# A state-space front with the last quarter's two left products added once, seven rows on GpSimd and totals in PSUM

### What is the reference?

```python
# x: coefficients (16, 128, 64, 2); one s4d kernel per batch item, then attention and FFN
dt = exp(log_dt);  A = -exp(inv_A_real) + 1j*A_imag;  dtA = A * dt[:, None]
Cc = B * C * (exp(dtA) - 1.0) / A
V = exp(dtA[:, :, None] * arange(1024))
h = 2.0 * einsum('chn,hnl->chl', Cc, V).real              # (16, 128, 1024)
h = h + attention(layernorm(h), wq, wk, wv, wo)           # 32 heads, 8 kv heads, 128 wide, rope, causal
h = h + x1 @ W.T + bias + sum_e coeffs*scales * (x1 @ A_e.T) @ Bf_e.T     # x1 = layernorm(h)
```

### What was edited?

The second left product of the last quarter goes to PSUM (`pair1`) and is added to the first, so that `result` of chunks 6 and 7 runs one matmul for each step rather than two. GpSimd makes rows 0 to 6 and VectorE row 7, whose magnitude stays in PSUM. The totals are reduced into PSUM and copied once to 32 columns; `spread_means` becomes four small matmuls with a constant table `groups`. The factor 2 moves from the reciprocal into the doubled identity, and the small e products move from GpSimd to VectorE, with cosines written as 1 - 2 sin^2. Late picks use other PSUM banks. `minus` is made on ScalarE. Filler matmuls (`fill`) stand between the jobs of TensorE. The order of work on each engine shifts accordingly. The attention and all that follows is as before.

```diff
@@ -40,7 +40,7 @@
...
 NG = SEQ // S4
-HEAD_COLS = NQ + 3 + 2 * NSTATE + S4
+HEAD_COLS = NQ + 3 + 2 * NSTATE
 
...
@@ -50,16 +50,16 @@
...
 QPARTS, LEFTS = 2, 4
-LEFT_COUNT = (2, 4, 6, 8)
+LEFT_COUNT = (2, 4, 6, 9)
+SUMMED = (3,)
 NMAG = 4
-PICK_BANKS = (0, 0, 0, 1, 0, 1, 0, 1)
-POOL_ROWS = (1, 2, 3, 4, 5, 7)
-PSUM_ROW = 6
+PICK_BANKS = (0, 0, 0, 0, 1, 2, 3, 0)
+POOL_ROWS = (0, 1, 2, 3, 4, 5, 6)
 JOB_PAIRS = (0, 1, 2, 0, 1, 2, 0, 1, 3, 2, 0, 1, 2, 0, 1)
...
 EARLY_SPLITS = 2
-WARM = (12,)
+WARM = (12, 3, 3, 7, 1, 4, 5, 4)
 GAP = 5824 + 1024
...
@@ -158,13 +158,13 @@
...
     plus, minus = sb("plus", [P, STEP_COLS], F32R), sb("minus", [P, STEP_COLS], F32R)
-    magic = sb("magic", [P, P + NG], F32R)
+    magic = sb("magic", [P, P], F32R)
     turns, rates = sb("turns", [P, NQ, 2, N], F32R), sb("rates", [P, NQ, 2, N], F32R)
...
     terms = sb("terms", [P, 3, BPC, N])
-    total, total_by = sb("total", [P, BPC]), sb("total_by", [P, S4, BPC, NA])
+    groups, total_by = sb("groups", [P, S4, NG]), sb("total_by", [P, BPC, NA])
     neg_means = sb("neg_means", [P, NG])
...
@@ -173,7 +173,7 @@
...
         decays, freqs, bre_bim = ss("decays", [P, NQ + 1, N]), ss("freqs", [P, NQ + 1, N]), ss("bre_bim", [P, 2, N])
-        steps_words = ss("steps", [P, (STEP_COLS + P + NG) // 2])
+        steps_words = ss("steps", [P, (STEP_COLS + P) // 2])
         steps = steps_words[:].bitcast(BF16)
...
@@ -190,32 +190,32 @@
...
         weights = ss("weights", [P, 2, BPC, N])
-        negative = ss("negative", [P, P])
+        twice = ss("twice", [P, 2, P])
 
...
     turn_ps, means_ps = pair_ps[3][:, 1, :], pair_ps[3][:, 0, CG * NP:CG * NP + NG]
+    total_ps = pair_ps[3][:, 0, CG * NP + NG:CG * NP + NG + BPC]
     result_ps = [pair_ps[3][:, 0, :], pair_ps[2][:, 1, :]]
-    pick_ps = [pair_ps[2][:, 0, :], pair_ps[3][:, 1, :]]
-    in_head, in_decays, in_freqs, in_b, in_steps, in_ident, in_coef = (
-        sem(f"in_{x}") for x in ("head", "decays", "freqs", "b", "steps", "ident", "coef"))
+    pick_ps = [pair_ps[2][:, 0, :], pair_ps[3][:, 1, :], pair_ps[1][:, 0, :], pair_ps[1][:, 1, :]]
+    in_head, in_decays, in_freqs, in_b, in_steps, in_ident, in_coef, in_groups = (
+        sem(f"in_{x}") for x in ("head", "decays", "freqs", "b", "steps", "ident", "coef", "groups"))
     dve_done, pool_done = sem("dve_done"), sem("pool_done")
...
     job_ready, job_read = sem("job_ready"), sem("job_read")
-    decay_ready, abs_ready, small_sin = sem("decay_ready"), sem("abs_ready"), sem("small_sin")
+    decay_ready, small_sin = sem("decay_ready"), sem("small_sin")
     far_ready = sem("far_ready")
...
     square_ready, inverse_ready, f_ready = sem("square_ready"), sem("inverse_ready"), sem("f_ready")
-    negative_ready, half_squared = sem("negative_ready"), sem("half_squared")
-    far_turn_ready = sem("far_turn_ready")
+    twice_ready, half_squared = sem("twice_ready"), sem("half_squared")
+    decay_less_one = sem("decay_less_one")
     half_decay_ready, vturn_ready = sem("half_decay_ready"), sem("vturn_ready")
-    em_ready, e_ready = sem("em_ready"), sem("e_ready")
     weights_ready, w_turned = sem("weights_ready"), sem("w_turned")
...
@@ -227,12 +227,10 @@
...
         offsets = head[:, NQ + 3:NQ + 3 + 2 * N].rearrange("q (r n) -> q r n", n=N)
-        by_four = head[:, NQ + 3 + 2 * N:NQ + 3 + 2 * N + S4]
-        by_group = magic[:, P:P + NG].bitcast(F32)
         br, bi = bre_bim[:, 0], bre_bim[:, 1]
...
         vturn, half_decay = t[:, 0, :], t[:, 11, :]
-        far_turn, far_abs, far_mag, far_sin, far_cos, far_re, far_im = (far[:, i, :] for i in range(7))
+        far_turn, far_abs, far_mag, far_sin, far_less, far_re, far_im = (far[:, i, :] for i in range(7))
 
...
@@ -276,7 +274,7 @@
...
         def mag_of(k):
-            if k != PSUM_ROW:
+            if k in POOL_ROWS:
                 return mag[:, k % NMAG]
...
@@ -302,6 +300,7 @@
...
             sp.dma_start(kept.ident[:], ins["ident"]).then_inc(in_ident, 16)
+            sp.dma_start(groups[:], ins["groups"].rearrange("q (s g) -> q s g", g=NG)).then_inc(in_groups, 16)
             sp.dma_start(lora_w[:], ins["lora_w"]).then_inc(in_lw, 16)
...
@@ -386,14 +385,10 @@
...
             dve.wait_ge(square_ready, 1)
-            r = count(v.reciprocal(den, den))
-            dve.wait_ge(vturn_ready, 1)
-            v.scalar_tensor_tensor(t[:, 2, :], vturn, -1.0, vturn, ALU.mult, ALU.max).then_inc(abs_ready, 1)
-            settle(r)
-            v.tensor_scalar(den, den, 2.0, None, ALU.mult).then_inc(inverse_ready, 1)
-            em, lim, lim2, square = t[:, 3, :], t[:, 4, :], t[:, 1, :], t[:, 10, :]
+            v.reciprocal(den, den).then_inc(inverse_ready, 1)
+            em, lim, square = t[:, 3, :], t[:, 4, :], t[:, 10, :]
 
...
@@ -404,15 +399,15 @@
...
             series(1.0 / 120)
-            dve.wait_ge(decay_ready, 1)
-            count(v.tensor_scalar(lim2, t[:, 5, :], -1.0, None, ALU.add))
             series(1.0 / 6)
-            dve.wait_ge(far_turn_ready, 1)
-            v.scalar_tensor_tensor(far_abs, far_turn, -1.0, far_turn, ALU.mult, ALU.max).then_inc(far_ready, 1)
             dve.wait_ge(half_decay_ready, 1)
...
             link(v.tensor_tensor(em, em, half_decay, ALU.mult))
-            v.copy_predicated(em, below[:], lim2).then_inc(em_ready, 1)
+            dve.wait_ge(decay_less_one, 1)
+            em_done = count(v.copy_predicated(em, below[:], t[:, 1, :]))
+            dve.wait_ge(in_ident, 16)
+            v.tensor_scalar(twice[:, 0, :], kept.ident[:], 2.0, None, ALU.mult).then_inc(twice_ready, 1)
+            v.tensor_scalar(twice[:, 1, :], kept.ident[:], -2.0, None, ALU.mult).then_inc(twice_ready, 1)
 
...
@@ -420,15 +415,23 @@
...
                             ALU.mult).then_inc(first_half, 1)
+            s1, sh, er, ei = (t[:, i, :] for i in (6, 7, 8, 9))
+            dve.wait_ge(small_sin, 2)
+            dve.wait_ge(half_squared, 1)
+            settle(em_done)
+            link(v.scalar_tensor_tensor(er, em, 1.0, sh, ALU.add, ALU.mult))
+            count(v.tensor_tensor(er, em, er, ALU.subtract))
+            e_done = count(v.scalar_tensor_tensor(ei, em, 1.0, s1, ALU.add, ALU.mult))
             dve.wait_ge(job_read, Q_JOB + 2)
...
 
-            er, ei = t[:, 8, :], t[:, 9, :]
             dve.wait_ge(f_ready, 1)
-            dve.wait_ge(e_ready, 2)
+            settle(e_done)
             v.tensor_tensor(w4[:, 0], f[:, 0:2], pair_of_channels(ei), ALU.mult)
...
@@ -443,7 +446,16 @@
...
                     dve.wait_ge(q_swapped[j * QPARTS // LEFTS], 32)
-                v.tensor_tensor(by_channel(lt[:, i, s]), per_step(i, s), per_channel(i, s), ALU.mult).then_inc(left_parts, 1)
+                out = lt[:, i, s]
+                if i == 1 and j in SUMMED:
+                    out = pair_ps[1][:].rearrange("q z (s x) -> q (z s) x", x=CA)
+                v.tensor_tensor(by_channel(out), per_step(i, s), per_channel(i, s), ALU.mult).then_inc(left_parts, 1)
+            def left_sum(j):
+                dve.wait_ge(left_parts, LEFT_COUNT[j] - 1)
+                s = part(j)
+                v.tensor_tensor(lt[:, 0, s], lt[:, 0, s], pair_ps[1][:].rearrange("q z (s x) -> q (z s) x", x=CA),
+                                ALU.add).then_inc(left_parts, 1)
 
...
@@ -456,9 +468,8 @@
...
                 dve.wait_ge(terms_ready, 1)
-                link(v.reduce_sum(total[:], terms[:, 2], mybir.AxisListType.X))
-                v.tensor_tensor(total_by[:], by_four.unsqueeze(2).unsqueeze(3).broadcast_to([P, S4, BPC, NA]),
-                                total[:].unsqueeze(1).unsqueeze(3).broadcast_to([P, S4, BPC, NA]), ALU.mult).then_inc(total_ready, 1)
+                link(v.reduce_sum(total_ps, terms[:, 2], mybir.AxisListType.X))
+                v.tensor_copy(total_by[:], total_ps.unsqueeze(2).broadcast_to([P, BPC, NA])).then_inc(total_ready, 1)
 
...
@@ -467,33 +478,34 @@
...
 
-            row(0)
             dve.wait_ge(w_turned, 1)
+            totals()
             left(0, 0)
-            totals()
             left(1, 0)
+            left(0, 1)
             left(1, 1)
-            left(0, 1)
             dve.wait_ge(means_kept, 1)
             centred(0)
+            left(0, 2)
             centred(1)
-            left(0, 2)
+            left(1, 2)
             x_low(0)
-            left(1, 2)
             centred(2)
             x_low(1)
-            left(1, 3)
             left(0, 3)
             centred(3)
+            dve.wait_ge(job_read, mag_job(6) + 1)
+            left(1, 3)
             x_low(2)
+            left_sum(3)
             centred(4)
-            row(6)
+            centred(5)
+            row(7)
+            centred(6)
             x_low(3)
-            centred(5)
+            centred(7)
             x_low(4)
-            centred(6)
             x_low(5)
-            centred(7)
             x_low(6)
...
@@ -510,9 +522,6 @@
...
 
-            pool.wait_ge(in_steps, 16)
```

(106 more changed lines are left out.)

### What does the profiler show before the change?

How to read it: one execution, slowest core, us unless ns; L and a number is a source line. 1 busy time by engine, 2 the same in 40 slices (tenths; PEclk the granted TensorE clock), 3 DMA queues, 4 the chain that set the end, 5 groups by cost and what they waited for, 6 DMA issues and landing times.

```text
span 345.8 us, 6789 instructions; the slowest of 8 cores (342.1 to 345.8 us)
## 1 busy us (share of the span) xinstructions
PE 327.4 (95%) x2688; PEld 290.7 (84%) x2688; DVE 243.6 (70%) x383; ACT 210.6 (61%) x402; POOL 94.0 (27%) x115
## 2 busy tenths in 40 slices
PE   5767979999899999999999999999999999999996
PEld 5545768899898899899899889989989997788984
DVE  5868939757789379478748937947873867798913
ACT  3885658256778188358738818845873857767410
POOL 3895994102231043024013104302401412000000
PEclk9666999999999999999999999999999999999999
DMA  7960029985426635725642663572564253562203
GB/s 145 301 165 2 4 80 291 272 274 190 160 101 201 203 121 183 229 79 167 177 181 101 190 224 121 167 247 75 150 191 171 102 180 121 179 248 91 94 0 121
DMA packets 16719, 54.46 MB, mean 157 GB/s; under 512 B 2096, under 2 KB 3632, under 8 KB 16688
## 3 DMA queue, kind: packets, MB, share of 16 engines
q1 hardware_dynamic: 15872, 51.41, 46.7%
q0 software_dynamic: 816, 2.62, 2.4%
HBM read 50.88 MB, written 2.10 MB: 153 GB/s over the span
## 4 chain that ended last, share of the span: by engine, by line
PE 91%; ACT 3%; DVE 3%; issue 1%; DMA 1%; DVEq 0%; POOL 0%
PE acc L991 13%; PE acc L993 13%; PE acc L992 13%; PE proj L991 11%; PE proj L993 11%; PE proj L992 11%; PE score L1112 4%; PE pair L765 3%; PE turn L1121 2%; PE pair L788 2%; PE turn L991 1%; PE turn L992 1%; PE turn L993 1%; ACT waves L636 1%; DVE total_by L460 1%
## 5 line engine op out<-in xcount | busy, mean ns | idle before, releaser
L1358 DVE TENSOR_TENSOR wl<-raw,wh 128x1024 fp32r<-128x1024 f32 x90 | 108.0, 1220 | 10.9 <-ACT wh L1196 10.5
L1196 ACT ACTIVATE wh<-raw 128x1024 fp32r<-128x1024 f32 x90 | 93.2, 1055 | 19.6 <-PE acc L993 17.3
L991 PE MATMUL proj<-xh,wh 128*128 128x256 f32 x336 | 95.9, 285 | 0.0
L992 PE MATMUL proj<-xl,wh 128*128 128x256 f32 x336 | 93.5, 278 | 0.0
L993 PE MATMUL proj<-xh,wl 128*128 128x256 f32 x336 | 93.5, 278 | 0.0
L992 PEld LDWEIGHTS proj<-xl,wh 128*128 128x128 f32 x336 | 63.4, 189 | 0.3
L991 PEld LDWEIGHTS proj<-xh,wh 128*128 128x128 f32 x336 | 63.2, 188 | 0.4
L993 PEld LDWEIGHTS proj<-xh,wl 128*128 128x128 f32 x336 | 63.4, 189 | 0.0
L1263 ACT ACTIVATE prob<-prob,stat 128x128 f32<-128x128 f32 x64 | 24.9, 391 | 54.3 <-DVE stat L1462 54.3
L991 PE MATMUL acc<-wh,oh 128*128 128x512 f32 x128 | 50.9, 398 | 0.0
L993 PE MATMUL acc<-wh,ol 128*128 128x512 f32 x128 | 50.3, 393 | 0.0
(11 more groups left out here) (219 smaller groups left out, 485.6 us busy)
## 6 DMA issues: line engine op xcount, KB each, us to landing
raw<-in_stream SPq DMA_DIRECT2D x92, 512.0 KB, 4.3
qsc<-qsc SPq DMA_DIRECT2D x4, 256.0 KB, 4.0
h_rows<-hx POOLq DMA_DIRECT2D x8, 128.0 KB, 4.8
h<-h_rows POOLq DMA_DIRECT2D x2, 512.0 KB, 11.6
out<-h SPq DMA_DIRECT2D x3, 256.0 KB, 2.1
bias<-in_bias POOLq DMA_DIRECT2D x1, 512.0 KB, 14.1
out<-h SPq DMA_DIRECT2D x2, 128.0 KB, 1.9
steps<-in_steps SPq DMA_DIRECT2D x1, 200.0 KB, 3.9
```

Of the source, the lines that this page charges most:

```text
L991: mm(out, wah, bh, start=start, stop=False)
L992: mm(out, wah, bl, start=False, stop=False)
L1196: nc.scalar.activation(dst, src, ACT.Copy).then_inc(done, 1)
L1358: v.tensor_tensor(dst, src, hi.bitcast(F32), ALU.subtract).then_inc(done, 1)
```

### What were the times without the change?

| | before |
|---|---|
| median of 3 runs | 345.01 us (345.01 to 345.89) |
| profiled execution, its time / span of the slowest core | 347.57 us / 345.8 us |
| spans of the 8 cores | 342.1 to 345.8 us |
| PE busy | 327.4 us (95%) |
| DVE, ACT, POOL busy | 243.6, 210.6, 94.0 us |
| chain that ended last | PE 91%, ACT 3%, DVE 3%, issue 1%, DMA 1% |
| first transformer matmul (`acc<-wh,xh`) | 50.53 us |

### What did the forecast say?

The front, with its chain through GpSimd, was taken as the bound: seven rows end at 40.0 us, plus 5.7 gives 45.7, 4.7 us earlier, nearly all reaching the end; predicted 340.3 us, range 338.2 to 343.6.

### Did it help?

Run time went down by 1.0%.

| | before | after |
|---|---|---|
| median time, 4 runs each | 345.11 us (345.01 to 345.89) | 342.23 us (341.80 to 342.44) |
| ratio to before | | 0.9895 (95% interval 0.987 to 0.992) |
| profiled execution, time / span of the slowest core | 347.57 / 345.8 us | 342.44 / 340.7 us |
| spans of the 8 cores | 342.1 to 345.8 us | 339.1 to 340.7 us |
| first projection matmul, 8 cores: median (range) | 47.7 us (46.8 to 50.5) | 44.3 us (43.9 to 45.4) |

The change is faster by 2.9 us. In some executions the cores of one or both dies run at a lower granted clock and the time is some 20 us or more longer; no figure here is from those. The end of the front (the stage that builds `h`) is taken as the start of the first projection matmul. All eight cores say more of it than the page, which shows the slowest core alone.

The account below looks back on a forecast made before the run.

Parts of the forecast that it names:

- the starting point of the difference: End of the front: 50.42 us on the page before, 45.7 after; nearly all of the 4.7 us should reach the end.
- the end that was forecast: End of the front: GpSimd's last row at 40.0 us plus 5.7 behind it gives 45.7 us.
- a tail of 5.7: Work behind GpSimd's last row: 6.2 us before (44.22 to 50.42), 5.7 us after the change.
- The clock: TensorE in the front: fillers keep the clock up and totals shrink to about 0.5 us; magnitudes some 3 us earlier.
- shift at its start: GpSimd's first row: small products taken off and negated constants gone, so start near 23.5 us rather than 25.05.
- sole setter of the end: GpSimd's seven rows in a run: 16.5 us, to 40.0 rather than 44.2, with the tail behind the last row.
- The halved matmuls: Last quarter, in the tail behind GpSimd's last row: halved matmuls take off some 0.5 us.
- The rival: Queues of TensorE (27 fillers, 0.4 us each cold) and VectorE: front 1.5 us later, 346.5 us; chance of slower 0.06.

### Why was the prediction right in direction and range, and too large in its gain?

**Main cause of the gain.** Two parts shorten the front (the stage ahead of the dense projections), and they add up. The filler matmuls hold TensorE's granted clock at 1.00, where it was 0.66 to 0.78 between 20 and 30 us in the kernel before; they are worth some 2 us. The summed left product, which saves TensorE 64 matmuls, is worth some 1.7. The median core's end of the front shows both:

| end of the front, us | with fillers | without |
|---|---|---|
| with the sum | 44.3 | 46.3 |
| without the sum | 45.8 (23 of the 27) | 48.1 |

The kernel before stands at 47.7, so all the rest of the change, taken together, moved the front by nothing or by 0.4 us the wrong way, and the time by nothing (ratio 1.0022, interval 0.9996 to 1.0048). Yet the fillers need that rest: put alone into the kernel before they made its front 1.6 us longer and its time 0.9% longer (1.0089, interval 1.0065 to 1.0114). There the clock still fell to 0.57 to 0.77 in one stretch between 24 and 32 us on every core, and the longest pause of the tail grew from a median of 1.09 us to 1.57. Which part of the rest turns this round is open. With all 27 fillers and no sum the front is at 48.8 and not near 45.8, for a reason of its own (below). In time, taking the fillers out used up the whole gain (1.0019, interval 0.9976 to 1.0063).

**Step that failed: the starting point of the difference.** The prediction took the end of the front from the page, 50.4 us, forecast 45.7 for the changed kernel, and took the difference of 4.7 us off the median time. The end came out near that, 45.3 us on the slowest core. But the page was of an execution of 347.57 us, 2.5 above the median of the runs, and of its worst core; the other seven began the first projection at 46.8 to 48.7 us, and their spread of the totals took 0.58 to 1.28 us, not 2.46. Median against median the front got shorter by 3.4 us, and the measured gain is 2.9, not 4.7.

**Luck in the end that was forecast.** It was added up as GpSimd's last row at 40.0 us and a tail of 5.7. Measured on the slowest core are 39.1 and 6.2: the row came 0.9 us early, and the tail was as long as before the change. The two misses cancelled in part.

**The clock: right.** The prediction said that the fillers would keep the clock up and that, with shorter totals, the magnitudes would come some 3 us earlier. The granted clock went from 0.50 between 24 and 28 us to 1.00 (slowest cores), the turning of the weights from 1.93 us to 1.09, the late magnitudes from 30.5 to 27.4 us on the median core. Without the fillers they came at 30.2, so nearly all of that is the fillers' work. The Trainium skill, "TensorE: Matmul & The Clock Gate", Part 1, has the throttled level as the default, which activity releases; by that page fillers in the idle stretches should hold the fast level, and the trace of the changed kernel agrees (1.00 in each stretch from 10 to 60 us, on every core).

**GpSimd: too small a shift at its start, and wrong in its role.** Forecast was that its first row would start 1.55 us earlier, from 25.05 to 23.5, and that seven rows would take 16.5 us. The seven took 16.4 us, but the start came at 22.7 us on the slowest core, and on the median core it moved by 3.1 us (25.0 to 21.9). With the small products put back it started 1.7 us later; so much of the 3.1 is theirs. The prediction also made GpSimd's last row the sole setter of the end, with a fixed tail behind it. With the small products put back its rows ended 1.7 us later and the front only 1.0. With neither sum nor fillers the rows ended 1.2 us earlier than before the change (40.6 against 41.8) and the front 0.4 later (48.1 against 47.7). In the changed kernel, slowest core, the last row ended at 39.09 us and TensorE took up its chunk only at 40.91, as it stood in a pause until 39.02 and had earlier chunks to finish. TensorE sets the end beside GpSimd.

**The halved matmuls: mis-sized.** They were put at 0.5 us and are worth 1.6 to 1.8 us (45.8 against 44.3, where the kernel without the sum has 4 fillers fewer; 48.1 against 46.3 without fillers). In the kernel without the sum 79 such matmuls ran in 1.32 us, so by this estimate the 64 that were saved are 1.1 us by themselves; the rest was not traced to a cause. Taken out of the changed kernel with its 27 fillers in place, the sum counts for far more: the front went to 48.8 us, 4.5 later, and the times were 346.89 us and more. That is one pause, of 1.4 to 4.4 us on the eight cores, on the last matmul of the front; with four fillers fewer, well ahead of it, it was gone and the front was at 45.8 us. Behind the pause the clock fell as well (0.50 between 52 and 54 us on the slowest core), and on seven of the eight cores the work behind the front took 1.2 to 1.8 us longer than in the changed kernel.

**What the pause is.** TensorE's instructions arrive in transfers of 16 KB (21 in the kernel before, 0.34 MB), and the pauses inside groups that wait for nothing come every 126 matmuls, whose loads and matmuls are about 252 instructions. In the kernel without the sum this boundary fell on the last matmul of the front, which waited up to 4.42 us; moved by four matmuls, that pause was gone. The Trainium skill, "Runtime: NRT & Kernel Launch", section "Instruction fetch mechanics", has the instructions fetched in 16 KiB blocks of 256, and the trace agrees with the size and the spacing. The same section calls the cost of crossing a boundary mostly hidden; here it isn't: 0.3 to 1.4 us at a boundary in the changed kernel's front, up to 4.4 without the sum, and the measurement decides. Why the transfer at that last boundary starts so late, 4.4 us behind the boundary before it, is not settled by these runs. In the kernel before with fillers and new totals the boundary falls on the last matmul of the front too, and the pause there is only 0.35 to 1.17 us, so its place alone does not make the price.

**The rival.** The prediction named the fillers standing in TensorE's queue as the strongest way to a slower kernel, at 346.5 us. In the changed kernel that did not happen. In the kernel before it did, by 3.1 us (0.9% of 345); at 0.4 us each the 27 fillers would be 10.8 us in TensorE's queue, but the front got only 1.6 us longer, about 0.5 of it in a longer pause at a boundary.

**What stays open.** The totals alone gave 0.9978 (0.9950 to 1.0006), which may be nothing. The other PSUM banks for the late picks and the order of the late rows were not tried by themselves. Nor was it tried why the cores' spans stay within 2.1 us only where fillers and sum are both present. What a part is worth depends on where the boundaries fall, as the sum shows: 1.6 to 1.8 us, or 4.5.

### What carries over to other kernels?

Before a baseline is taken from a page, look at where the same stage ends on every core: here the page's core was 2.8 us worse than the median. In a stage of many tiny matmuls count TensorE's instructions and look for pauses in the middle of a group; a few matmuls more or less can move a boundary onto or off the last one, and four fewer were worth 2.9 us of the front here, though in another kernel the same place cost at most 1.2. Filler matmuls are to be tried in the kernel that they are meant for, with the clock read in every stretch: the same 27 made the changed kernel's front 2.0 us shorter and the older one's 1.6 us longer.

### What was not expected of the hardware?

- A pause of 4.42 us before the last of 48 matmuls of one group, with one 16 KB instruction transfer in it; 1.4 to 4.4 us on the eight cores.
- Pauses of 0.3 to 1.4 us at a distance of 126 matmuls in the front of the changed kernel, at a granted clock of 1.00.
- In the kernel without the sum, the seven cores with a pause of 1.7 to 4.4 us on the last matmul have a granted clock of 0.83 to 0.89 between 50 and 60 us; the core with a pause of 1.41 us has 1.00.
- With the fillers taken out of the changed kernel the granted clock from 20 to 30 us differs from core to core (0.66 to 0.83), and the cores' spans differ by 7 us (339.8 to 346.8); with fillers and sum by 2.1 us (338.6 to 340.7).
